# A graph network's row gathers without the padding tile and without a copy, and its output scaling shared by VectorE and ScalarE

**Profiler page.** The page is one execution under the profiler, slowest core; times in us unless marked ns, Lnnn a source line. Parts: engine busy times, 40 slices in busy tenths (PEclk is TensorE's granted clock), DMA queues, the critical chain, the costliest instruction groups (busy, mean ns, idle before and its releaser), DMA issues.

```text
span 3400.2 us, 49367 instructions
## 1 busy us (share of the span) xinstructions
PE 2183.7 (64%) x7888; PEld 1157.0 (34%) x7888; DVE 2399.1 (71%) x4892; ACT 1001.1 (29%) x2206; POOL 2518.7 (74%) x2370
## 2 busy tenths in 40 slices
PE   3991002777776777777888996666666666436664
PEld 1220001222222333333222334666666665312221
DVE  5992003777775777876778787777877777449998
ACT  0002312555553333331111112333333333112222
POOL 5777776777775777776777774888888888877772
PEclk9995556888887888886677665555555555568887
DMA  4637953766666887886777774454445554369885
GB/s 164 215 96 254 358 174 95 198 186 178 183 188 162 208 216 206 210 210 170 216 205 211 208 216 104 74 80 80 75 79 75 78 77 76 34 191 320 292 286 200
DMA packets 547317, 581.89 MB, mean 171 GB/s; under 512 B 332692, under 2 KB 351039, under 8 KB 547246
## 3 DMA queue, kind: packets, MB, share of 16 engines
q1 hardware_dynamic: 215530, 247.18, 24.8%
q10 hardware_dynamic: 212548, 260.06, 22.6%
q0 software_dynamic: 119168, 73.96, 16.4%
HBM read 336.87 MB, written 235.06 MB: 168 GB/s over the span
## 4 chain that ended last, share of the span: by engine, by line
POOL 44%; issue 20%; DVE 14%; DMA 10%; PE 8%; ACT 1%; SPq 1%; POOLq 1%; DVEq 1%; ACTq 0%
POOL work L543 31%; POOL agg L586 11%; DMA agg<-work 3%; PE psum L1040 2%; POOL y_d L597 2%; PE psum L1041 2%; DVE work L1474 2%; DVE work L1445 2%; DVE psum L1455 2%; DVE psum L1462 2%; DMA work<-xpos,src_g 2%; DVE work L1467 2%; DMA work<-table,last_g 2%; PE psum L1029 1%; DVE work L1294 1%
## 5 line engine op out<-in xcount | busy, mean ns | idle before, releaser
L1294 DVE TENSOR_TENSOR_SCAN work<-work,psum 64x512 f32<-64x512 f32 x582 | 729.0, 1266 | 170.1 <-PE psum L1041 114.4
L586 POOL DMA_INDIRECT agg<-work x392 | 628.3, 1603 | 119.5 <-issue 107.3
L597 POOL DMA_INDIRECT y_d<-xl,dst_s x392 | 395.3, 1008 | 155.2 <-issue 114.5
L543 POOL DMA_INDIRECT work<-in_x_dram,dst_g x392 | 380.4, 970 | 144.0 <-issue 118.9
L543 POOL DMA_INDIRECT work<-table,last_g x392 | 369.9, 943 | 138.8 <-issue 114.7
L543 POOL DMA_INDIRECT work<-xpos,src_g x392 | 369.9, 944 | 134.5 <-issue 110.3
L543 POOL DMA_INDIRECT work<-table,first_g x392 | 369.8, 943 | 134.0 <-issue 117.1
L1002 PE MATMUL psum<-ident,work 64*128 64x64 f32 x1960 | 244.5, 266 | 309.9 <-DVE work L1294 306.9
L1002 PEld LDWEIGHTS psum<-ident,work 64*128 64x128 f32 x1960 | 185.0, 167 | 635.0 <-issue 635.0
L1109 PE MATMUL psum<-work,ident 128*128 128x512 f32 (+1 forms) x392 | 233.4, 751 | 204.0 <-DVE work L1474 133.7
L986 PE MATMUL psum<-ident,work 128*128 128x128 f32 x392 | 74.0, 321 | 397.4 <-ACT work L734 307.0
(11 more groups left out here) (162 smaller groups left out, 4162.9 us busy)
## 6 DMA issues: line engine op xcount, KB each, us to landing
work<-same_d SPq DMA_DIRECT2D x392, 128.0 KB, 3.3
work<-agg SPq DMA_DIRECT2D x96, 520.0 KB, 5.2
work<-in_x_dram ACTq DMA_DIRECT2D x72, 512.0 KB, 5.5
agg<-fill ACTq DMA_DIRECT2D x49, 520.0 KB
agg<-fill ACTq DMA_DIRECT2D x98, 260.0 KB
xpos<-work ACTq DMA_DIRECT2D x48, 528.0 KB, 4.9
part_d<-work ACTq DMA_DIRECT2D x98, 256.0 KB
table<-work ACTq DMA_DIRECT2D x196, 128.0 KB
```

What stands on the lines that cost most here:

```text
L543: gp.indirect_dma_start(out_, None, table[:, :], rows_).then_inc(done, 16)
L586: gp.indirect_dma_start(agg_d[j // 2][:, :], bass.IndirectOffsetOnAxis(ap=add_i[m % 4][:, j:j + 1], axis=0), ga[m % 4][:, j * G:(j + 1) * ...
L597: gp.indirect_dma_start(y1_d[:, :], index(dst_s, 0, chunk, j), xl[:, (chunk * TPC + j) * F:(chunk * TPC + j + 1) * F], None, bounds_check= ...
L1294: v.tensor_tensor_scan(back(out_[0:F, :], l), back(flags[0:F, :], l), back(data[0:F, :], l), start, ALU.add, ALU.max).then_inc(done, 1)
```

**Old kernel.**

| stretch, us | what runs | TensorE | VectorE | ScalarE | GpSimd | granted clock |
|---|---|---|---|---|---|---|
| 85 to 600 | first stage, its end | 204.92 | 224.44 | 81.76 | 380.18 | 0.70 |
| 600 to 1080 | round 1 | 352.34 | 339.92 | 251.55 | 348.26 | 0.81 |
| 1080 to 1560 | round 2 | 348.93 | 371.31 | 170.51 | 351.73 | 0.86 |
| 1560 to 2040 | round 3 | 423.31 | 366.05 | 77.65 | 362.64 | 0.66 |
| 2100 to 2900 | edge stage | 524.21 | 634.23 | 280.23 | 664.67 | 0.50 |
| 3060 to 3380 | output stage | 198.00 | 293.81 | 95.10 | 217.89 | 0.84 |

**Computes.**

```python
# L0: three rounds, then the maximum over groups of four neighbouring columns
for W, b in ((W0, b0), (W1, b1), (W2, b2)):
    feat = concat([x[dst], x[src] - x[dst]], -1)
    agg = segment_max(relu(feat @ W + b), dst)      # nodes without edges: 0
    x = concat([x, agg], -1)
l0 = max(x.reshape(n, 64, 4), -1)
y = layernorm(x0 + l0)
# L1: weighted sum over the edges, projection, unit length
agg = segment_sum(edge_weight[:, None] * y[dst], src)
o = agg @ weight + bias
out = layernorm(y + o / max(norm(o), 1e-12))
```

**Modification.**

- The tile that holds padding alone is no longer gathered, added or scattered; the counts of the waits follow.
- x[dst] is gathered straight into xl; before it went into one of four tiles, and a second transfer copied that into xl.
- The last scan (edge stage) runs on partitions 64 to 127; ScalarE fills one of two PSUM banks for it, where before there was one.
- The mask, the group maxima and the row sums of the edge stage lie in PSUM.
- In the output stage ScalarE squares the mean column, and scales 8 of the 16 node rows of each partition, one instruction for each; VectorE scales the other 8.

```diff
+            def real(chunk, j):
+                return chunk * TPC + j < E_TILES
+            gp.memset(xl[:, E_TILES * F:NT * F], 0.0)
             def gather_x(n):
                 u = n % 4
-                stored(gp, x_put[u], n, n // 4, depth=4)
+                if n >= 4:
+                    gp.wait_ge(x_got[u], 64 * (n // 4))
                 for j in range(TPC):
-                    fetch(xi[u][:, j * F:(j + 1) * F], x, index(dst_g, 0, n, j), x_got[u])
+                    if real(n, j):
+                        fetch(xl[:, (n * TPC + j) * F:(n * TPC + j + 1) * F], x, index(dst_g, 0, n, j), x_got[u])
...
-            stepped(sp, [(put, 0)], NCH, 4)
...
             def fill3(n, k, u):
                 act.wait_ge(q3["d_in"][u], 48 * k + 48)
-                freed(act, q3["scan"], n, depth=1)
+                freed(act, q3["scan"], n)
                 act.nop(nofuse=True)
-                act.activation(p_s3[0:F, :], pl[u][0:F, :], ACT.Copy).then_inc(q3["fill"], 1)
+                act.activation(p_s3[u % 2], pl[u][F:P, :], ACT.Copy).then_inc(q3["fill"], 1)
...
-                act.activation(byf(f_s1[n % 2], G)[0:m, :, 0:F], f_psum[n % 4][0:m], ACT.Square).then_inc(f_sq1, 1)
+                act.activation(byf(f_s1[n % 2], G)[0:m, :, 0:F], f_psum[n % 4][0:m], ACT.Square)
+                act.wait_ge(f_mean, n + 1)
+                act.activation(byf(f_s1[n % 2], G)[0:m, :, F:G], stats[u][0:m, 6 * NPP:7 * NPP].unsqueeze(2), ACT.Square).then_inc(f_sq1, 1)
...
+            def scale_f(n):
+                u, m = n % F_DEEP, parts_f(n)
+                act.wait_ge(f_y, 2 * n + 1)
+                for k in range(NPP - BY_ACT, NPP):
+                    ins = act.activation(f_row[u][0:m, k * F:(k + 1) * F], f_psum[n % 4][0:m, k, :], ACT.Copy,
+                                         scale=stats[u][0:m, 7 * NPP + k:7 * NPP + k + 1])
+                ins.then_inc(f_ya, 1)
             def store_f(n):
                 u = n % F_DEEP
+                act.wait_ge(f_ya, n + 1)
                 act.wait_ge(f_y, 2 * n + 2)
...
-            slots(NG + 1, [(root1_f, 1), (root2_f, 3), (square2_f, 2), (square1_f, 0), (store_f, 3)])
+            slots(NG + 1, [(root1_f, 1), (root2_f, 3), (square2_f, 2), (square1_f, 0), (scale_f, 3), (store_f, 3)])
...
                 if n >= 4:
                     pe.wait_ge(f_y, 2 * (n - 4) + 2)
+                    pe.wait_ge(f_ya, n - 3)
...
+            v.tensor_copy(mask3, mask[:, :, :]).then_inc(q3["mask"], 1)
...
-                v.tensor_tensor(eqm, eq[w], mask[:, :, :].unsqueeze(1).to_broadcast([P, 2, 3, P]), ALU.mult).then_inc(q3["eqc"], 1)
+                v.tensor_tensor(eqm, eq[w], mask3.unsqueeze(1).to_broadcast([P, 2, 3, P]), ALU.mult).then_inc(q3["eqc"], 1)
...
                 v.tensor_tensor(mean, byf(f_agg[a][0], G)[0:m, :, F:G], byf(f_agg[a][1], G)[0:m, :, F:G], ALU.add).then_inc(f_mean, 1)
-                ve.wait_ge(f_mean, 2 * n + 1)
-                v.tensor_tensor(byf(f_s1[n % 2], G)[0:m, :, F:G], mean, mean, ALU.mult).then_inc(f_mean, 1)
...
-                v.tensor_tensor(byf(f_row[u])[0:m], f_psum[n % 4][0:m], spread(stats[u][0:m, 7 * NPP:8 * NPP], F),
-                                ALU.mult).then_inc(f_y, 1)
+                at = NPP - BY_ACT
+                v.tensor_tensor(byf(f_row[u])[0:m, 0:at], f_psum[n % 4][0:m, 0:at],
+                                spread(stats[u][0:m, 7 * NPP:7 * NPP + at], F), ALU.mult).then_inc(f_y, 1)
```

More of the change, by code:

```diff
@@ L50 @@
 NT = NCH * TPC
+E_TILES = -(-E // P)
 EP = NCH * CH
@@ L77 @@
 H_STEPS = 14
-assert DUMMY + 2 * P <= NTAB and NG == 2 * A_STEPS and HI % 2 == 0 and Z_RUN * Z_BLOCKS == HI and RP * NPP == N - NG * GR and NTAB >= DUMMY + P and 0 < LAST_ROW < CH
+assert NT - E_TILES == 1 and NCH % 4 == 2 and DUMMY + 2 * P <= NTAB and NG == 2 * A_STEPS and HI % 2 == 0 and Z_RUN * Z_BLOCKS == HI and RP * NPP == N - NG * GR and NTAB >= DUMMY + P and 0 < LAST_ROW < CH
 def stepped(eng, stages, total, depth=2):
@@ L183, in build @@
         a_gm, a_sum, a_inv = psum[:, 7, 0:NPP * 16], psum[:, 7, 256:256 + NPP], psum[:, 7, 256 + NPP:256 + 2 * NPP]
-        p_b3, p_s3 = psum[:, 6, :], psum[:, 7, :]
+        p_b3, p_s3 = psum[:, 6, :], [psum[F:P, 0, :], psum[F:P, 1, :]]
+        mask3 = psum[:, 7, 0:3 * P].rearrange("p (b f) -> p b f", b=3)
+        sum3_v = [psum[:, 7, 3 * P + q * TPC:3 * P + (q + 1) * TPC] for q in range(2)]
+        gm3 = psum[:, 7, 3 * P + 2 * TPC:3 * P + 2 * TPC + TPC * 16]
         gm = [psum[:, 7, 288 + q * TPC * 16:288 + (q + 1) * TPC * 16] for q in range(2)]
@@ L216, in build @@
         pos_n = carve(NB * P * 2)
-        xi = [carve(TPC * F) for _ in range(4)]
         zero_row = carve(HI)
@@ L240, in build @@
         fs4 = [fs[0], fs[1], ms[0], ms[1]]
-        gm3 = [carve(TPC * 16) for _ in range(2)]
         before_p3 = place[0]
@@ L264, in build @@
         F_DEEP, A_DEEP = 6, 4
+        BY_ACT = NPP // 2
         place[0] = 0
@@ L334, in in_fours, with short_got @@
             return stage
+        def short_got(l, u, n):
+            at_end = isinstance(n, int) and n == NCH - 1
+            return 16 * ((u == 1) * ((l > 0) + (l in (0, 2) and at_end)) + (u == 0) * (l > 0))
         def uses(u):
@@ L353, in build @@
         c_v, c_same, c_rows, c_out, c_tr, c_dst = sem("c_v"), sem("c_same"), sem("c_rows"), sem("c_out"), sem("c_tr"), sem("c_dst")
-        x_got, x_put = [sem(f"x_got{u}") for u in range(4)], [sem(f"x_put{u}") for u in range(4)]
+        x_got = [sem(f"x_got{u}") for u in range(4)]
         h_free, h_made, h_v, h_pe, h_tr, h_pos, h_out = (sem(f"h_{t}") for t in ("free", "made", "v", "pe", "tr", "pos", "out"))
@@ L374, in build @@
         q12[1].update(sems("q1", "fb_ready ts_ready", "", ""))
-        q3 = sems("q3", "ys_ready fill scan gb_ready gmax sub sq var std y_ready yt_ready yts z_ready zs eq eqc "
+        q3 = sems("q3", "mask ys_ready fill scan gb_ready gmax sub sq var std y_ready yt_ready yts z_ready zs eq eqc "
                   "add_i sum_ready ga_ready", "d_add", "d_in d_y")
@@ L378, in build @@
         f_in = [sem(f"f_in{u}") for u in range(A_DEEP)]
-        n_made, f_mean = sem("n_made"), sem("f_mean")
+        n_made, f_mean, f_ya = sem("n_made"), sem("f_mean"), sem("f_ya")
         f_sum, f_sq1, f_nrm, f_std1, f_unit, f_h, f_sq2, f_var, f_std2, f_y = (
@@ L424, in _ @@
             sp.dma_start(srcf_d.rearrange("(c k) -> c k", k=CH), n_srcf).then_inc(c_out, 16)
[L426 to L429, removed]
-            stepped(sp, [(put, 0)], NCH, 4)
             sp.wait_ge(c_out, 16 * OUT_EARLY)
-            for u in range(4):
-                sp.wait_ge(x_put[u], 16 * uses(u))
             phase_end(sp, 1)
@@ L466, in load3 @@
                 sp.nop(nofuse=True)
-                sp.dma_start(sn[u][0:F, :], same_d[bass.ds(e0(3, n) + 1, CH)].partition_broadcast(F)).then_inc(q3["d_in"][u], 16)
-                sp.dma_start(pl[u][0:F, :], o2_d[:, bass.ds(e0(3, n), CH)]).then_inc(q3["d_in"][u], 16)
+                sp.dma_start(sn[u][F:P, :], same_d[bass.ds(e0(3, n) + 1, CH)].partition_broadcast(F)).then_inc(q3["d_in"][u], 16)
+                sp.dma_start(pl[u][F:P, :], o2_d[:, bass.ds(e0(3, n), CH)]).then_inc(q3["d_in"][u], 16)
                 freed(sp, q3["eq"], n, depth=4)
@@ L477, in _ @@
             for q in range(2):
-                sp.wait_ge(q3["d_add"][q], 32 * NCH)
+                sp.wait_ge(q3["d_add"][q], 32 * NCH - 16 * q)
             def load_sums(n):
@@ L483, in load_sums @@
                     sp.wait_ge(f_sum, n - A_DEEP + 1)
-                    sp.wait_ge(f_mean, 2 * (n - A_DEEP) + 1)
+                    sp.wait_ge(f_mean, n - A_DEEP + 1)
                 for q in range(2):
@@ L490, in load_y @@
                 rows_in = [sp.value_load(need_i[0:1, q * (NG + 1) + NG - n:q * (NG + 1) + NG - n + 1],
-                                         min_val=16 * TPC, max_val=16 * TPC * uses(q)) for q in range(4)]
+                                         min_val=16 * TPC - 16 * (q == 0), max_val=16 * TPC * uses(q)) for q in range(4)]
                 for q in range(4):
@@ L543, in fetch @@
                 gp.indirect_dma_start(out_, None, table[:, :], rows_).then_inc(done, 16)
+            def real(chunk, j):
+                return chunk * TPC + j < E_TILES
+            gp.memset(xl[:, E_TILES * F:NT * F], 0.0)
             def gather_x(n):
                 u = n % 4
-                stored(gp, x_put[u], n, n // 4, depth=4)
+                if n >= 4:
+                    gp.wait_ge(x_got[u], 64 * (n // 4))
                 for j in range(TPC):
-                    fetch(xi[u][:, j * F:(j + 1) * F], x, index(dst_g, 0, n, j), x_got[u])
+                    if real(n, j):
+                        fetch(xl[:, (n * TPC + j) * F:(n * TPC + j + 1) * F], x, index(dst_g, 0, n, j), x_got[u])
             for n in range(NCH):
                 gather_x(n)
+            for u in range(4):
+                gp.wait_ge(x_got[u], 64 * uses(u) - 16 * (u == 1))
             phase_end(gp, 1)
```

(57 more changed lines are left out.)

**Predicted.** GpSimd was taken to bound all stages up to the last, VectorE in a ring with ScalarE the last; 3405.6 - 24 (gathers, missing tile, edge stage) + 27 (output stage) gave 3409 us, range 3384 to 3430.

**Effect.** Change in run time: +0.71%.

The changed kernel takes 3427.52 us (median of 4 runs, 3426.13 to 3428.88) against 3403.45 us of the kernel before in the same session, a ratio of 1.0071 with the interval 1.0052 to 1.009. Its profiled execution has a span of 3424.1 us, 23.9 us more than before.

The account below looks back on a forecast made before the run.

Parts of the forecast that it names:

- no measurable change: Whole kernel: 3409 us against 3405.6, leaning to slower; within 0.2% was given 0.30, slower by over 0.2% 0.38.
- The step that carried the sum away: Edge stage: mask and small tiles in PSUM and two fill buffers touch engines that are not its limit; gain 3 us.
- the halved pass: Output stage: halving VectorE's 1.22 us scaling pass saves 0.6 us of VectorE per group.
- the copies, ahead of the root: Output stage: eight copies delay ScalarE's next root by some 1.1 us; net +0.45 us a group, about +22 us.
- TensorE's sum waiting for them: Output stage: TensorE's next sum waits for the copies and the square behind it ends later; some 5 us more.
- the strongest way to clearly slower: Output stage: copies, TensorE's sum and squares close a ring of 8.6 us a group, +0.9 us each; about 3425 us.
- gathering in place: First stage: removes most of GpSimd's 14.6 us wait for copies into xl and the last copy; about 13 us saved.
- the missing tile: Dropping one tile of 392 saves a slot in each of four gather stages, one add, one y scatter: about 8 us.
- an add's 1.55 us as untouched by VectorE: Edge stage: a scatter-add already takes 1.55 us beside VectorE and ScalarE work; part of the 3 us term.
- GpSimd was the limit: Up to the last stage: GpSimd, issuing row gathers and scatter-adds one behind the other, bounds the kernel; VectorE and ScalarE do not.

**Why the prediction's range held and its sum did not.**

The prediction said 3409 us, within 3384 to 3430, no measurable change with a lean to slower. The time, 3427.5 us, is in the range and 0.7% above the kernel before, which is the side it leaned to, but near the range's upper end: the forecast of no measurable change did not hold. The step that carried the sum away is that of the edge stage; in the output stage the sum was close, but not for the reason given.

**The main cause of the measured outcome is the place of the eight new copies (each scales one node row out of PSUM) in ScalarE's order in the output stage, +29 us.** With the output stage as before and the rest of the change kept, the kernel took 0.9987 of the kernel before; with the new output stage alone on the kernel before, 1.0089; and with the copies one place earlier, no work taken away, 1.0000, against 1.0071 for the change. The copies stood between the small square (of the mean column), which lets VectorE's norm reduce start, and the next root (of that reduce's sums), which VectorE waits for next. The reduce takes 1.24 us, the copies 1.74 and the store's issue 0.34 us more: VectorE's wait for the root rose from 0.28 to 1.02 us a group. The second part is a ring: TensorE's next sum may overwrite its banks only when the copies are done, ScalarE squares that sum, the small square follows, then the next copies. The chain of work that ended last runs through it in the changed kernel; these are its longer pieces from 3251 to 3268 us (start, us, what; shorter ones are left out):

```profile
3251.56 1.64 ACT work L930 x8
3253.33 5.31 PE psum L1134 x8
3258.67 0.42 ACT work L904
3259.09 0.50 issue
3259.81 1.64 ACT work L930 x8
3261.47 0.34 ACTq L938
3261.85 0.23 ACT work L911
3262.31 0.26 DVE work L1480
3262.60 1.24 DVE psum L1482
3263.93 1.23 DVE psum L1489
3265.35 0.69 DVE work L1502
3266.04 1.12 DVE work L1494
3267.46 1.74 ACT work L930 x8
```

From copies to copies it goes once by TensorE's sum (8.25 us) and once by the root and VectorE (7.65 us). Which way it goes depends on how long TensorE's sum takes, and that varies with the clock that TensorE is granted: three sums in a row of the changed kernel, each begun after TensorE had stood 2.95 us, took 3.67 us (from 3261.58 us, granted clock 1.00, the upper level of 2.4 GHz), 5.30 us (from 3253.33 us, 0.69, between the levels) and 6.71 us (from 3243.67 us, 0.54, near the lower level of 1.2 GHz). The first 46 distances between scaling passes, sorted by the sum of the step:

| TensorE's sum, us | groups, changed kernel | mean distance, changed, us | kernel before, us | copies one place earlier, us |
|---|---|---|---|---|
| 3.6 to 3.7 | 14 | 7.72 | 7.69 | 7.71 |
| 5.1 | 6 | 7.95 | none | none |
| 5.2 to 5.4 | 19 | 8.32 | 7.67 | 7.72 |
| 6.1 to 6.7 | 7 | 9.67 | 7.71 | 7.70 |
| all 46 | 46 | 8.30 | 7.69 | 7.71 |

In the kernel before the sums were as uneven, but nothing waited for them. With the copies in their place a group with a short sum costs what it cost before, so the late root alone costs next to nothing against the halved pass; the loss lies in the groups with a long sum, where the sum and the 2.95 us up to the next one (8.25 us with a sum of 5.30, but 6.62 with one of 3.67) are longer than VectorE's 7.7 us. That is read from the groups of these profiles; no run held the clock.

Over 49 groups the two waits of VectorE rose by 34.1 us (for the root) and 39.2 us (ahead of the norm reduce). On the other side the halved pass gave 0.53 us a group (1.14 to 0.61 us from its start to the next instruction's), the square of the mean column with its gap 0.29 us, together 40 us, and VectorE's instruction behind the root was 0.12 us shorter (197 ns in the mean, 315 before), some 6 us. That leaves some +27 us by these rows, and 29.0 were measured.

**The output stage, step by step.** The prediction held that the copies, ahead of the root, would cost +22 us net of the halved pass, and TensorE's sum waiting for them some 5 more, +27 in all; 29.0 us were measured. That the sum came so near is luck: by the waits the root cost 34.1 us, of which the halved pass gave back 26, so some +8, and TensorE's ring some +25 (39.2 us less the 14 us in which the mean column was squared before). The steps were mis-sized one by one: the eight copies were put at 2.0 us and took 1.74, and the root was put 1.1 us late and came 0.74 us late. What happened is nearer to what the prediction named as the strongest way to clearly slower, a ring of the copies, TensorE's sum and the squares at 8.6 us a group and a time of 3425 us: the ring closed, at 8.30 us in the mean. The Trainium skill ("ScalarE: Activation LUTs", section "What ACT_TABLE_LOAD costs") gives an instruction with immediate scale and bias 186 ns and 0.833 ns an element, 93 ns more for a scale read from a partition's own pointer, and an overlap of 93 ns back to back. By it one copy of 64 elements takes some 332 ns, as an estimate, and the trace has 333; eight would take some 2.0 us, and the trace has 1.74, so these copies, which read PSUM, overlap more here than the Trainium skill says.

**The gathers.** Some 13 us for gathering in place and 1.27 us a stage for the missing tile were predicted ahead of the edge stage, some 18 us; 21.8 were measured, 13.6 of them in the first stage, where GpSimd's 14.6 us of waiting are gone. The three rounds gained 8.2 us where the missing tile's slots make 3.8; no run shows where the rest comes from.

**The failed step: the edge stage.** The prediction gave the new placement of mask and small tiles a gain of 3 us, and the missing tile's add and scatter some 3 more; the stage lost 16.7 us instead. Two things were wrong. The prediction took an add's 1.55 us as untouched by VectorE, although the mean of the adds was 1603 ns: adds that began during VectorE's mask product (the comparisons of the edges times the mask) took 2.02 us in the mean (30 of them from 2110 to 2940 us in the kernel before), all others 1.57. With the mask alone put back into SBUF the changed kernel shows it in two rows of its timeline:

```profile
2505.96 0.96 DVE L1418 TENSOR_TENSOR work<-work,mask 128x768 f32<-128x768 f32 x1
2506.04 2.30 POOL L598 DMA_INDIRECT agg<-work  x1 [0.30 <-issue]
```

and in the changed kernel, with the mask in PSUM:

```profile
2183.21 0.95 DVE L1420 TENSOR_TENSOR work<-work,psum 128x768 f32<-128x768 f32 x1
...
2183.39 1.55 POOL L598 DMA_INDIRECT agg<-work  x1 [0.31 <-issue]
```

The Trainium skill ("GPSIMD Engine Reference", section 1, Specifications) says that GpSimd shares its SBUF interfaces with VectorE and collides with VectorE instructions that have two SBUF inputs. The trace agrees: the product has two with the mask in SBUF and one with it in PSUM, and 2.30 became 1.55 us.

So the change does what such a move can do, 45 ns for each of 391 adds, 17.6 us. But the prediction held that GpSimd was the limit and VectorE and ScalarE were not, and that was the second error. A second ring ran beside it: VectorE's comparisons free a buffer, the load of the edges' source numbers (srcf_d) fills it, ScalarE fills the scan's bank behind that load and copies the sums behind the fill, and the adds start on the sums. (In the kernel before, too, ScalarE stood 415 of the 800 us from 2100 to 2900 us until that load had landed; how much slack the ring had there was not measured.) With faster adds GpSimd ran into that ring and waited 63.8 us for the sums, and the ring itself had grown longer: the load landed after 4.1 us where it took 3.3, and VectorE's two smaller comparisons of a chunk took 365 ns each where they took 305 (2100 to 2900 us). With the edge stage as before the whole took 1.0027 of the kernel before instead of 1.0071, with intervals apart (1.0013 to 1.0041, and 1.0052 to 1.009); with only the three tiles back in SBUF and the scan still on the upper partitions a chunk was back at 9.00 us from 9.27 and the load at 3.4 us, so neither the partitions nor the second bank did it; with the mask alone back, 9.03 and 3.6 us. That the mask's place sets the pace of the stage is shown by the profiles. In the time of the whole it shows less clearly: 1.0068 with the three tiles back and 1.0046 with the mask alone, and both intervals overlap that of the changed kernel. Why the load lands later with the mask in PSUM is not shown: in the changed kernel the adds run closer together and more of their transfers may fall beside the load, which would do it, but no run separated that, nor the later load from the slower comparisons. How much of the 16.7 us belongs to it varies too: two other kernels with the same edge stage needed 885.3 and 889.6 us from the first add to the last, where the changed one needed 897.8 and the one before 881.4.

**The sum.** -21.8 us ahead of the edge stage, +16.7 in it and +29.0 behind it make +23.9 us; the prediction had -18, -6 and +27. So the edge stage alone was 23 us off, and the other two, some 4 and 2 us off, nearly cancel.

**What to carry to other kernels.**

Work given to an engine that is mostly idle costs by its place in that engine's order: eight copies that hold a root and TensorE's next sum cost 29 us of 3400, and one place earlier, in a gap that the trace showed as idle, nothing. A wait that closes a ring through TensorE also makes the kernel pay for every stretch at a lower granted clock, which cost this kernel nothing before. Before a stage is called bound by one engine, close the other rings and compare their periods: a gain on the first is worth only the distance to the second, and in the edge stage none of the gain was left. A tile moved out of SBUF does free GpSimd from VectorE's product, which pays only where GpSimd's next work is ready.

**What was not expected of the hardware.**

- An indirect scatter-add that begins during a VectorE product of two SBUF tiles is held up: 2.02 us in the mean and up to 2.32 us, against 1.57. With one of the two in PSUM, seven such adds of the changed kernel took 1.56 us in the mean.
- Eight ScalarE copies of 64 elements with a scale from each partition took 1.74 us from PSUM, some 0.20 us apart, where four from SBUF took 1.06 us, 0.24 us apart.
- The same eight matmuls of a sum took 3.67 us at a granted clock of 1.00 and 6.71 us at 0.54, within 20 us of one another, each after the same 2.95 us of standing still; the kernel felt it only where something waited for the sum.
- Moving the mask to PSUM took a collision from GpSimd's adds, and the stage still became slower, 9.13 to 9.27 us a chunk where it had 9.00 to 9.05.
